# Softmax on 128 partitions with the read-out inside, fewer waits in the combine's VectorE loop, and two small operations moved off GpSimd

**Profiler page.** The page is one execution under the profiler, slowest core; times in us unless marked ns, Lnnn a source line. Parts: engine busy times, 40 slices in busy tenths (PEclk is TensorE's granted clock), DMA queues, the critical chain, the costliest instruction groups (busy, mean ns, idle before and its releaser), DMA issues. The chain is left out here.

```text
span 3419.1 us, 83094 instructions
## 1 busy us (share of the span) xinstructions
PE 2996.6 (88%) x19961; PEld 2717.1 (79%) x19961; DVE 2937.0 (86%) x8489; ACT 1985.3 (58%) x4227; POOL 2405.9 (70%) x2884
## 2 busy tenths in 40 slices
PE   2888888799999999999247689999999999999998
PEld 1666666688888898898235489999999898999998
DVE  4888888788888888888779889999999899999998
ACT  1666666233333333233037677888878787878786
POOL 2888888677777777777124377777777777777775
PEclk8999999999999999999669999999999999999999
DMA  3666666666666666666148733333334343444442
GB/s 119 232 239 242 237 240 232 203 194 193 189 191 193 194 192 193 190 191 177 34 131 272 244 115 106 113 108 111 112 112 113 107 114 105 113 109 112 111 112 77
DMA packets 318197, 544.54 MB, mean 159 GB/s; under 512 B 72786, under 2 KB 141898, under 8 KB 317710
## 3 DMA queue, kind: packets, MB, share of 16 engines
q1 hardware_dynamic: 261442, 435.12, 38.6%
q0 software_dynamic: 56448, 104.73, 13.6%
q10 hardware_dynamic: 144, 3.20, 0.2%
HBM read 329.93 MB, written 214.24 MB: 159 GB/s over the span
## 5 line engine op out<-in xcount | busy, mean ns | idle before, releaser
L1504 POOL DMA_INDIRECT cb_ax<-run_tab,cb_last_edge x392 | 386.7, 987 | 137.8 <-issue 116.6
L849 POOL DMA_INDIRECT at_kv<-kv_tab,at_idx x392 | 397.3, 1014 | 120.2 <-issue 119.2
L855 POOL DMA_INDIRECT at_qd<-q_tab,at_idx x392 | 373.6, 953 | 119.5 <-issue 111.0
L1056 ACT ACTIVATE at_ex<-at_z,minus_one 128x512 f32<-128x512 f32 x196 | 141.8, 724 | 422.6 <-DVE at_z L896 422.6
L1018 PE MATMUL at_acc<-at_xn,at_phi 128*128 128x257 f32 x1568 | 373.5, 381 | 0.0
L226 POOL DMA_INDIRECT pos_tab<-pj_number,pj_pos x294 | 300.0, 1020 | 81.1 <-issue 50.6
L1768 ACT ACTIVATE cb_xm<-cb_x,cb_mb,cb_rs 128x256 f32<-128x256 f32 x392 | 214.5, 594 | 217.2 <-POOL cb_mb L1523 217.2
L180 PE MATMUL at_psK<-mixks_high,at_xnT_low 128*128 128x386 f32 x784 | 299.9, 382 | 33.2 <-DVE at_z L896 33.2
L1018 PEld LDWEIGHTS at_acc<-at_xn,at_phi 128*128 128x128 f32 x1568 | 289.6, 190 | 33.1
L1519 POOL TENSOR_TENSOR cb_rs<-cb_ve,neg_half 128x2 f32<-128x2 f32 x196 | 144.3, 736 | 176.0 <-DVE cb_nm L1604 173.4
L182 PE MATMUL at_psK<-mixks_high,at_xnT_high 128*128 128x386 f32 x784 | 267.7, 341 | 0.0
(11 more groups left out here) (294 smaller groups left out, 11010.0 us busy)
## 6 DMA issues: line engine op xcount, KB each, us to landing
pj_x<-in_x_dram SPq DMA_DIRECT2D x98, 512.0 KB
kv_tab<-pj_pr SPq DMA_DIRECT2D x98, 512.0 KB
at_x<-in_x_dram SPq DMA_DIRECT2D x98, 512.0 KB
cb_x<-in_x_dram SPq DMA_DIRECT2D x196, 256.0 KB, 2.8
out_dram<-cb_y SPq DMA_DIRECT2D x196, 256.0 KB
skip_tab<-at_skip SPq DMA_DIRECT2D x98, 258.0 KB
cb_ax<-skip_tab SPq DMA_DIRECT2D x196, 129.0 KB, 3.1
q_tab<-pj_pr SPq DMA_DIRECT2D x98, 256.0 KB
```

The source lines that it names most:

```text
L849: nc.gpsimd.indirect_dma_start(out=kv[st.slot(6)][:, n, :], out_offset=None, in_=K.kv_tab[:, :], in_offset=bass.IndirectOffsetOnAxis(ap=id ...
L855: nc.gpsimd.indirect_dma_start(out=qd[st.slot(6)][:, n, :], out_offset=None, in_=K.q_tab[:, :], in_offset=bass.IndirectOffsetOnAxis(ap=idx ...
L1504: nc.gpsimd.indirect_dma_start(out=ax[st.slot(8)][:, n, 0:C], out_offset=None, in_=K.run_tab[:, :], in_offset=bass.IndirectOffsetOnAxis(ap ...
```

**Timings so far.**

| what | us |
|---|---|
| median of three runs | 3422.37 (3422.02 to 3422.45) |
| the profiled execution | 3420.85, its span 3419.1 |
| busy: TensorE, VectorE, ScalarE, GpSimd | 2996.6, 2937.0, 1985.3, 2405.9 |
| `project`, one step of a unit | 5.52 (VectorE's `pj_mr` at 399.96, 405.48 and 411.00) |
| `softmax`, from its first transfer to the transfer of the weights | 1647.72 to 1735.27 |
| `readout`, first to last instruction | 1742.01 to 1751.81 |
| `combine`, one step of half a unit | 6.77 (VectorE's `cb_oT_low` at 2610.67, 2617.44, 2624.21) |
| queue q14, instructions, whole kernel | 144 packets, 1.18 MB |
| queue q14 in 2100 to 3300 (`combine`) | 103 packets, 0.84 MB |
| queue q14 in 800 to 1500 (`attend`) | none |

**Task.**

```python
xn = layernorm(x)                                  # 50,000 x 256
q, k, v = projections of xn @ W_n2m.T              # 4 heads of 32
kj = k[src] + e                                    # 50,000 edges, sorted by dst
alpha = (q[dst] * kj).sum per head / sqrt(32)
alpha = softmax of alpha over the edges of one dst
gnn = segment_sum((v[src] + e) * alpha, dst)       # then a gated skip, and a 256-wide projection
mix = linear attention of xn: phi(q) @ (phi(k)^T v) / (phi(q) . sum phi(k)), then @ wo + bo
x = x + gnn + mix
x = x + layernorm(x) @ ffn.T + bias
```

**Patch.**

- `attend`: a unit's scores go from SBUF straight to `score_tab`, whose rows are now edges (4 floats, 16 bytes each). The transpose on TensorE (`at_psS`), the copy on ScalarE (`at_scT`) and TensorE's waits for them go. One transfer writes 128 pieces of 64 bytes; before it wrote 16 rows of 512 bytes.
- `softmax`: 128 partitions of 392 edges. The second long scan is replaced by one elementwise instruction a head, with a gate scanned once. Heads are handed between VectorE and ScalarE one by one, and `readout`'s instructions lie between the scans. The weight table is written as 13 pieces of 784 bytes from each of 128 partitions.
- `setup`: five more small loads bring the destinations in the new layout, and a few constants change.
- `project`: the addition of EPS and the copy of the statistics go from GpSimd to VectorE.
- `combine`: eleven waits of each VectorE step are left out; no operation changes.

```diff
# attend
-                        late.wait(sp, scT_copied)
-                        sp.dma_start(to, scT[late.s][:]).then_inc(sc_out[late.s], 16)
+                        late.wait(sp, sc_done)
+                        if late.last():
+                            late.back(1).wait_dma(sp, sc_out)
+                        sp.dma_start(edge_tiles(K.score_tab, late), sc[late.s][:]).then_inc(sc_out[late.s], 16)
...
-                        nc.tensor.transpose(psS, sc[score.s][:].rearrange("p h t -> p (h t)"),
-                                            K.ident[:]).then_inc(scT_done, 1)
...
-                        nc.scalar.copy(scT[score.s][:], psS[0:H * T, :]).then_inc(scT_copied, 1)
# project, VectorE
+                        st.wait(dve, mv_done, T)
+                        st.wait_free(dve, pow_done)
+                        nc.vector.tensor_scalar(ve[st.s][:], mv[st.s][:, :, 1], EPS, None, ALU.add).then_inc(ve_done, 1)
...
+                        st.wait(dve, mr_done)
+                        nc.vector.tensor_copy(K.stat_at(st.j), mr[st.s][:].rearrange("p t a -> p (t a)")
+                                              ).then_inc(stat_done, 1)
# project, GpSimd
-                        st.wait(pool, mv_done, T)
-                        nc.gpsimd.tensor_scalar(ve[st.s][:], mv[st.s][:, :, 1], EPS, None, ALU.add).then_inc(ve_done, 1)
...
-                        kept.wait(pool, mr_done)
-                        nc.gpsimd.tensor_copy(K.stat_at(kept.j), mr[kept.s][:].rearrange("p t a -> p (t a)")
-                                              ).then_inc(stat_done, 1)
# softmax
-        raw = t.sb("sm_raw", [NU, H, U])
+        raw = t.sb("sm_raw", [P, FE, H])
...
-                    for h in range(H):
-                        ins = nc.vector.tensor_tensor_scan(to[:, h, along], gate[:, along], frm[:, h, along],
-                                                           start[:, h:h + 1], op0, op1)
+                def fix_head(n, h, to):
+                    way, op0, op1, empty, _ = scans[n]
+                    first = (kept_on if op0 == ALU.mult else open_on if way == "on" else open_back)
+                    return nc.vector.scalar_tensor_tensor(out=to[:, h, :], in0=first[:], scalar=start[:, h:h + 1],
+                                                          in1=to[:, h, :], op0=op0, op1=op1)
...
-                sp.dma_start(K.wgt_tab.rearrange("(u r) e -> u (r e)", r=WR),
-                             wgt[:].rearrange("u h e -> u (h e)")).then_inc(wgt_out, 16)
+                sp.dma_start(K.wgt_tab.rearrange("w (p f) -> p w f", p=P), wgt[:]).then_inc(wgt_out, 16)
# combine, VectorE: the waits left out
-                        st.wait_free(dve, S["ge"])
...
-                        d.wait_free(dve, S["y"], slots=4)
-                        d.wait_free(dve, S["xm"], HT, slots=4)
...
-                        st.wait_free(dve, S["q"])
...
-                        d.wait_free(dve, S["ve"])
...
-                        d.wait_free(dve, S["rs"])
...
-                        d.wait_free(dve, S["mb"])
...
-                        a.wait_free(dve, S["db"], HT)
...
-                        m.wait_free(dve, S["Y"])
...
-                        a.wait_free(dve, S["N"])
...
-                        b.wait_free(dve, S["F"])
```

More of the change, by code:

```diff
@@ L55 @@
 WR = 3 * H + 1
+FE = NU * U // P
+EP = P * FE
+FULL = E // FE
+REST = E - FULL * FE
+assert FULL == P - 1
 GW = C + 1
@@ L271, in setup @@
         src_f = t.sb("src_f", [NU, U])
+        same = t.sb("same", [NU, U + 1])
         dst_f = t.sb("dst_f", [NU, U + 2])
@@ L345, in _ @@
                 sp.dma_start(K.run_tab[E:E + 1, :], zero_row[:]).then_inc(fills_out, 16)
-                sp.wait_ge(fills_out, 32)
+                sp.wait_ge(win_filled, 1)
+                for to, frm in window_loads:
+                    sp.dma_start(to, frm, allow_slow_non_contiguous=True).then_inc(win_in, 16)
+                sp.wait_ge(score_filled, 1)
+                sp.dma_start(K.score_tab[E:EP, :].rearrange("e h -> (e h)").rearrange("(p f) -> p f", p=16), no_score[:]).then_inc(fills_out, 16)
+                sp.wait_ge(win_in, 16 * len(window_loads))
+                sp.wait_ge(fills_out, 48)
             @block.gpsimd
@@ L773, in attend @@
         prod = t.sb("at_prod", [P, T, C])
-        sc = [t.sb(f"at_sc{s}", [P, P // T, T]) for s in range(2)]
-        scT = [t.sb(f"at_scT{s}", [H * T, P]) for s in range(2)]
+        sc = [t.sb(f"at_sc{s}", [P, T, H]) for s in range(2)]
         skip = [t.sb(f"at_skip{s}", [P, T, GW]) for s in range(2)]
@@ new lines, in softmax @@
+        score = t.sb("sm_score", [P, H, FE])
+        fwd = t.sb("sm_fwd", [P, H, FE])
+        whole = t.sb("sm_whole", [P, H, FE])
+        prob = t.sb("sm_prob", [P, H, FE])
+        share = t.sb("sm_share", [P, H, FE])
+        left = t.sb("sm_left", [P, H, FE])
+        wgt = t.sb("sm_wgt", [P, WR, FE], BF16)
+        dst_f = t.sb("sm_dst_f", [P, FE + 2])
+        same = t.sb("sm_same", [P, FE + 1])
+        pen = t.sb("sm_pen", [P, FE + 1])
+        floor = t.sb("sm_floor", [P, FE])
+        open_on, open_back, kept_on = [t.sb(f"sm_{n}", [P, FE]) for n in ("open_on", "open_back", "kept_on")]
@@ new lines, in softmax @@
+        tiny = t.sb("sm_tiny", [P, 1])
+        gmin = t.sb("sm_gmin", [P, 3, H])
+        hand = t.sb("sm_hand", [P, H])
+        gates = t.sb("sm_gates", [H, 3, P])
+        chain = t.sb("sm_chain", [H, P])
+        carry = t.sb("sm_carry", [H, P + 2])
+        start = t.sb("sm_start", [P, H])
+        MT = t.sb("ro_MT", [P, DC, D])
+        kvm = t.sb("ro_kvm", [P, DC, P])
+        kvT = t.sb("ro_kvT", [P, DC, P])
+        ks = t.sb("ro_ks", [P, DC, P])
+        psX = t.psum("sm_psX", [P, 512])
@@ L1099, in softmax @@
+        scans = [("on", ALU.add, ALU.max, -BIG, 0), ("back", ALU.add, ALU.max, -BIG, 1),
+                 ("on", ALU.mult, ALU.add, 0.0, 2), ("back", ALU.add, ALU.max, -BIG, 1)]
         with nc.Block() as block:
@@ new lines, in gate_of, with along_of, scan_head @@
+                def gate_of(n):
+                    way, op0 = scans[n][0], scans[n][1]
+                    gate = pen if op0 == ALU.add else same
+                    return gate[:, 0:FE] if way == "on" else gate[:, 1:FE + 1]
+                def along_of(n):
+                    return slice(None) if scans[n][0] == "on" else slice(None, None, -1)
+                def scan_head(n, h, frm, to):
+                    way, op0, op1, empty, _ = scans[n]
+                    along = along_of(n)
+                    return nc.vector.tensor_tensor_scan(to[:, h, along], gate_of(n)[:, along], frm[:, h, along],
+                                                        empty, op0, op1)
@@ new lines, in hand_over, with take_over @@
+                def hand_over(n, to):
+                    end = FE - 1 if scans[n][0] == "on" else 0
+                    nc.vector.tensor_copy(hand[:], to[:, :, end]).then_inc(hand_ready, 1)
+                def take_over(n):
+                    way, op0, op1, empty, g = scans[n]
+                    along = along_of(n)
+                    nc.vector.memset(carry[:], empty)
+                    dve.wait_ge(turned, n + 1)
+                    chained(nc.vector.tensor_copy(chain[:], psX[0:H, 0:P]))
+                    nc.vector.tensor_tensor_scan(carry[:, 1:P + 1][:, along], gates[:, g, along], chain[:, along],
+                                                 empty, op0, op1).then_inc(carry_ready, 1)
+                    dve.wait_ge(turned_back, n + 1)
+                    chained(nc.vector.tensor_copy(start[:], psZ[:, 0:H]))
@@ new lines, in fix_head @@
+                def fix_head(n, h, to):
+                    way, op0, op1, empty, _ = scans[n]
+                    first = (kept_on if op0 == ALU.mult else open_on if way == "on" else open_back)
+                    return nc.vector.scalar_tensor_tensor(out=to[:, h, :], in0=first[:], scalar=start[:, h:h + 1],
+                                                          in1=to[:, h, :], op0=op0, op1=op1)
+                for d in range(DC):
+                    ins = nc.vector.tensor_copy(ks[:, d, :], K.M[:, d, D:D + 1].to_broadcast([P, P]))
@@ new lines, in _ @@
+                ins.then_inc(ks_ready, 1)
+                nc.vector.memset(floor[:], -BIG)
+                chained(nc.vector.tensor_copy(dst_f[:], K.dst_win[:]))
+                chained(nc.vector.tensor_tensor(same[:], dst_f[:, 1:FE + 2], dst_f[:, 0:FE + 1], ALU.is_equal))
+                chained(nc.vector.tensor_scalar(pen[:], same[:], -1.0, BIG, ALU.add, ALU.mult))
+                for g, gate in ((0, pen[:, 0:FE]), (1, pen[:, 1:FE + 1]), (2, same[:, 0:FE])):
+                    chained(nc.vector.tensor_reduce(gmin[:, g, 0:1], gate, AX_X, ALU.min))
@@ L1155, in _ @@
+                nc.vector.tensor_copy(wgt[:, 3 * H, :], same[:, 0:FE]).then_inc(flags_ready, 1)
+                dve.wait_ge(gates_turned, 1)
```

(191 more changed lines are left out.)

184 lines of the change are left out of this document (63 added, 121 removed).

**After the run.** The edit saved 4.9% of the run time.

The changed kernel takes 3256.41 us, median of four runs (3255.73 to 3258.09), against 3422.41 us (3422.02 to 3425.63) before: a ratio of 0.9514, 95% interval 0.9497 to 0.953.

What follows compares the result with a forecast made beforehand. Each of four changed stages had its own bound, such as VectorE in project and a nearly full TensorE in attend. 3422 - 90 - 36 - 12 - 34 = 3250 us, forecast as 3252 us for more setup work; range 3225 to 3345 us.

Steps and rivals of the forecast that it cites:

- combine: In the combine: about 22 VectorE stops of 4.2 us go with eleven waits out of every step, 90 us.
- `project`: In `project`: two operations leave the full GpSimd for VectorE, the step falls from 5.52 to near 5.15 us, 36 us.
- softmax: In softmax: second scans become elementwise work, first scans and reciprocal shrink, the read-out falls into gaps; 34 us.
- `attend`: In `attend`: TensorE is nearly full, and a transpose delaying it by 0.11 to 0.2 us goes; 12 us.
- the reason given for the largest term: In the combine: VectorE's loop is loaded again at its end; 88 waits out of it keep it resident, 90 us.
- a scattered write: In softmax: the scattered weight write gives back some of the gain; no size of its own was given.
- The rival that the forecast named for slower: In `attend`: 64-byte score writes hold up gathers by 1 us in each of 98 steps, 3486 us; chance of slower 0.02.

**Why the prediction was right, and where it was not.**

The forecast was 3252 us and faster; measured were 3256.41 us against 3422.41 us. Three of its four large terms came near their size (forecast and measured: combine 90 and 94.3 us, `project` 36 and 32.9, softmax 34 and 39.9) and one did not come (`attend`, 12 forecast, and a stage 0.6 us longer). That the total is within 5 us is partly luck: what combine and softmax gave more, 10 us, made up for most of the 16 us that `attend` and `project` gave less. And the reason given for the largest term was incomplete.

**The main cause of the outcome: VectorE's loop in the combine is no longer fetched anew in every pass.** Before, VectorE stood still about 4.2 us after every eight steps, 83.7 us in 1200 us of trace and 91.9 us in the whole stage (22 stops), while 103 packets of instructions came in the 1200 us. After, that wait is gone, one packet comes from 2000 to 3150 us, and the combine is 94.3 us shorter of 164.3 in all. The forecast put 90 us on this from those stops, and the size was right. The missing 2 to 3 us are what the eleven waits cost by themselves, 0.12 us a pass of eight steps.

**The reason given for it was only half the truth.** The forecast read the stop as a loop too long to stay loaded, cured because eleven waits a step, "88 out of the loop", leave it. The compiled loop is in fact 57 instructions shorter, 236 for 293: the trace has 88 fewer waits a pass, but only 46 fewer semaphore instructions and 11 fewer register instructions, since other instructions carry the rest of the waits. And length is not what decides: with the waits put back into the changed kernel, the loop long again, it took 3258.82 us, no stop; with 40 small memsets of an unused tile set ahead of the loop in the kernel before, and every wait kept, it took 3339.42 us in place of 3422; with the waits back and 64 such memsets ahead, the changed kernel took 3309.18 us and the stops were there again. What fits all six kernels that were timed (these three, the two compared, and the kernel before with only the eleven waits left out) is the place: a loop that lies in four blocks of 128 instructions, the size of a packet, is fetched anew in every pass (293 instructions begun at place 125 or 100 of a block), and one that lies in three is not (begun at 37 or 36). That one block more is fetched ahead, so that four blocks and one ahead are more than is held, fits the five packets a pass but was not tested by itself. The change had two cures in it, each enough alone. Taking out the waits, alone in the kernel before, gave 3334.93 us, since 236 instructions can't reach four blocks. The rest of the change, through more VectorE code in the stages ahead, had, as a side effect, moved the loop's start by 39 instructions to a place where the long one fits as well. A forecast that asked only how long the loop is would have called the waits needed, and missed by 90 us on the same change without them.

The Trainium skill, page "Runtime: NRT & Kernel Launch", section "Instruction fetch mechanics", says that most engines hold 32 KiB of instructions, 512 of them, in two lines of 16 KiB, and that a taken branch to a page not held forces a fetch before the engine goes on. The trace agrees with the second part (packets start 1.0 us after the branch, and VectorE stands still). On the first, 32 KiB fit what is seen here (three blocks of 8 KB that stay, and one ahead), but two lines do not. What counts here goes in packets of 8 KB: by two lines of 256 instructions, filled ahead, the 293 would be expected to fall out from any of the places tried, and from two of the four they did not. The measurement decides.

**Attend: a step of the forecast that failed.** It said that TensorE is nearly full there and that a transpose off it gives 12 us. TensorE did get less to do (673.8 us busy in 700, where it had 677.0), and the stage took 1022.8 us after 1022.2. TensorE is busy for 96 to 97% of it, but GpSimd is the engine that sets the step: 784 gathers, with gaps between them that come to 238.7 us before and 238.6 after, none of them longer than some 0.3 us. Its 76% of busy time hides this, as the 0.30 us between two gathers is not counted as busy and yet is not free. With one gather of eight left out of the changed kernel, the stage took 971.6 us and the kernel 3206.82 us. How long GpSimd's gathers take differs from run to run, and the stage with them: 1022.2, 1029.7 and 1030.2 us in three traces with the old `attend`, 1022.8, 1021.9 and 1017.0 us in three with the new one, at 771 to 779 us of gathers in the first three and 766 to 772 us in the others. Whether a few us of that are the change's stays open; the gaps between gathers are the same in all six. The rival that the forecast named for slower, writes of 64 bytes that hold up the gathers, did not come either: DMA's share of that stretch is 0.66 in both kernels, and GpSimd's step is 10.3 us in both.

**Project: right in kind, a little too large.** The forecast was that VectorE's wait for GpSimd ends, that two operations of about 0.2 us move over, and that the step falls from 5.52 to 5.15 us, bound by VectorE, 36 us in all. The wait is gone, the operations take 0.17 and 0.20 us, VectorE waits for no other engine and is busy for 424.1 of 450 us, the step is 5.22 us, and the stage is 32.9 us shorter.

**Softmax: the total near, the sum not.** 34 us were forecast, 39.9 came. But the terms that the forecast names are 12 us for four second scans, 4.4 for four first scans, 3 for the reciprocal and 10 for the read-out, 29.4 us in all, and it takes something off that for a scattered write: 34 is not their sum. The same terms measured 9.2 us (the four corrections take 10.0 us where the second scans took 19.2; one takes 2.24 us and not 1.8, and the one whose heads lie between subtractions takes 3.3 from end to end), 4.0, 2.6 and 10.4, some 26 us, and the write gave nothing back: 6.8 us from its issue to the next stage against 6.7 before. The other 14 us lie between and around these operations, for which the forecast had no term. The four ways from a first scan to its correction take 8.0 us in place of 14.8, the stretch between the scans for the maximum and those for the sum 0.9 in place of 4.3 (part of its work now lies between the heads of that correction), and the stretch behind the last correction, without the reciprocals, 4.6 us less; ahead of the first scan 1.2 us came on top. So the 34 came near by luck.

**What to carry to other kernels.**

Where an engine stands still once a pass of a hardware loop, for "issue", and the instruction queue moves packets in step with it, look at where the loop lies as well as at how long it is: a few instructions more ahead of it can take the stop away, and a few more elsewhere can bring it back in a kernel that nobody meant to touch. A loop short enough to fit from any place is the cure that lasts: here 236 instructions, which can't reach a fourth block of 128. And before work is taken off the fullest engine, see which engine never waits for another: here GpSimd, at 76% busy, set the step of a TensorE at 97%.

**What the runs showed of the hardware.**

- VectorE's instructions come in packets of 8 KB, 128 instructions. A loop of 293 in four of them cost five packets a pass and a stop of 4.2 us, or of 2.4 to 2.5 us with more of the loop in its first block (28 instructions, not 3); in three it cost none.
- Forty added memsets made a kernel 83 us faster (3422 to 3339 us), with the loop behind them unchanged.
- 88 waits in a pass of eight steps were 57 instructions, and cost 0.12 us a pass (54.30 against 54.18 us).
- An indirect gather of 128 rows holds GpSimd for 0.95 us in the median (1.02 and 0.95 in the mean of the two kinds, 2.05 the longest) and leaves 0.30 us ahead of the next one, even where nothing holds it up. Eight a unit are 10.3 us.
- In the combine TensorE and VectorE are both busy for over 99.7% of 1080 us, at a step of 6.77 us.
